# Reordering a fused projection stage: queries, values, keys, with the value stores between them

**Profiler page.** The page is one execution under the profiler, slowest core; times in us unless marked ns, Lnnn a source line. Parts: engine busy times, 40 slices in busy tenths (PEclk is TensorE's granted clock), DMA queues, the critical chain, the costliest instruction groups (busy, mean ns, idle before and its releaser), DMA issues.

```text
span 1440.1 us, 24830 instructions
## 1 busy us (share of the span) xinstructions
PE 1277.1 (89%) x8247; PEld 897.4 (62%) x8296; DVE 801.6 (56%) x1572; ACT 607.0 (42%) x938; POOL 394.8 (27%) x560
## 2 busy tenths in 40 slices
PE   6779696969696958859998998999998899999998
PEld 5758585858585856624443443444443588888887
DVE  5543453535353526858886887888884333333332
ACT  5343433333233312026665665666666523222222
POOL 2242313131313133132222222222222232322332
PEclk9999898989898988969999999999999999999999
DMA  7011202020202025593544455464400101111100
GB/s 263 1 47 32 70 4 70 8 66 8 66 8 66 8 75 106 77 118 54 82 69 69 68 88 84 68 98 67 68 17 24 34 19 28 29 29 29 29 0 29
DMA packets 90213, 78.32 MB, mean 54 GB/s; under 512 B 27904, under 2 KB 79104, under 8 KB 89856
## 3 DMA queue, kind: packets, MB, share of 16 engines
q1 hardware_dynamic: 90112, 76.98, 26.7%
HBM read 47.19 MB, written 29.36 MB: 53 GB/s over the span
## 4 chain that ended last, share of the span: by engine, by line
PE 71%; issue 11%; POOL 5%; DVE 5%; ACT 3%; DMA 2%; SPq 2%; POOLq 0%; DVEq 0%; ACTq 0%
PE big L507 20%; PE bank L531 13%; PE bank L1661 10%; PE bank L1629 9%; PE big L1646 9%; PE bank L507 6%; DVE part_mx L1341 2%; PE bank L488 2%; DMA v_groups<-va 2%; POOL part_l L854 2%; ACT PT L1102 1%; PE bank L1626 1%; DVE X L1279 1%; POOL gT_l L651 1%; SPq L732 1%
## 5 line engine op out<-in xcount | busy, mean ns | idle before, releaser
L1341 DVE TENSOR_REDUCE part_mx<-bank 128x1 f32<-128x512 f32 (+2 forms) x576 | 365.6, 685 | 92.5 <-PE bank L1629 90.7
L1102 ACT ACTIVATE PT<-big 128x1024 f32<-128x1024 f32 (+3 forms) x384 | 298.8, 809 | 238.9 <-PE big L1646 235.9
L1629 PE MATMUL bank<-K,Q 96*128 96x128 bf16 (+2 forms) x1280 | 202.3, 267 | 12.3 <-DVE part_mx L1341 3.8
L1646 PE MATMUL big<-Q,K 99*128 99x512 bf16 (+3 forms) x768 | 190.3, 332 | 21.5 <-issue 17.6
L926 POOL TENSOR_SCALAR_AFFINE_SELECT PT<-PT 128x256 f32<-128x256 f32 x256 | 103.1, 405 | 351.8 <-ACT PT L1102 349.1
L579 ACT ACTIVATE silu<-big 128x512 f32<-128x512 f32 x128 | 76.4, 597 | 289.6 <-PE big L507 280.3
L1629 PEld LDWEIGHTS bank<-K,Q 96*128 96x128 bf16 x1280 | 100.9, 99 | 140.9 <-DVE part_mx L1341 80.3
L1661 PE MATMUL bank<-PT,Vg 128*32 128x512 f32 (+3 forms) x1536 | 166.0, 504 | 1.5 <-ACT PT L1102 1.3
L531 PE MATMUL bank<-wd_h,gT_h 128*128 128x256 f32 x512 | 150.6, 294 | 12.3 <-ACT va L1037 11.9
L651 POOL TENSOR_TENSOR gT_l<-silu,gT_h 128x512 fp32r<-128x512 f32 x64 | 84.6, 1322 | 256.2 <-ACT gT_h L585 256.2
L531 PE MATMUL bank<-wd_l,gT_h 128*128 128x256 f32 x512 | 146.7, 287 | 0.0
(11 more groups left out here) (213 smaller groups left out, 2136.4 us busy)
## 6 DMA issues: line engine op xcount, KB each, us to landing
Q<-q_parts SPq DMA_DIRECT2D x192, 64.0 KB, 4.8
K<-k_parts SPq DMA_DIRECT2D x96, 128.0 KB, 5.4
v_groups<-va SPq DMA_DIRECT2D x32, 256.0 KB, 2.4
Vg<-v_groups SPq DMA_DIRECT2D x16, 512.0 KB, 8.1
X<-in_x SPq DMA_DIRECT2D x8, 512.0 KB, 9.6
o_groups<-Lg SPq DMA_DIRECT2D x16, 256.0 KB, 2.1
o_in<-o_groups SPq DMA_DIRECT2D x32, 128.0 KB, 2.5
out<-X SPq DMA_DIRECT2D x8, 512.0 KB, 2.9
```

Source lines behind the costliest of these rows:

```text
L1102: act.activation(PT[:, h0:h0 + 2, 0:w], st[:, :, 0:w], ACT.Exp, scale=SCALE).then_inc(p_done.sem, 1)
L1341: dve.tensor_reduce(part_mx[:, g % 2, col:col + (nh - 1) * CT + 1:CT, slot], s, AX.X, ALU.max).then_inc(ring_free.sem, 1)
L1629: last = pe.matmul(s[:, j * nk * P:(j + 1) * nk * P], Q[g][0:PARTS, qt // CT, h0 + j, qt % CT * P:(qt % CT + 1) * P], K[g][0:PARTS, h0 + j ...
L1646: last = pe.matmul(big[pair][:, j * CW:j * CW + w], K[g][0:ROWS, h, kb * P:(kb + 1) * P], Q[g][0:ROWS, qc, h, CW - w:CW], start=True, stop ...
```

**Timings so far.**

- median of 3 runs: 1440.82 us (1439.72 to 1442.26)
- the profiled execution's own time: 1441.83 us
- its span: 1440.1 us
- busy, share of the span: TensorE 89%, VectorE 56%, ScalarE 42%, GpSimd 27%
- mean granted clock of TensorE: 0.950

**Task.**

```
x = x + 0.5 * ffn(layernorm(x))              # ffn: (silu(x Wg) * (x Wu)) Wd, hidden 1024
x = x + attn(layernorm(x))
x = x + 0.5 * ffn(layernorm(x))

attn(x):  q, k, v = x Wq, x Wk, x Wv
  mem   = sum over 4 memories of w[m] * (s(q) mem[m]) / clip(s(q) norm[m])    # s = elu + 1, w = softmax of the means
  local = causal softmax attention of 16 heads, 16 wide
  out   = (g * mem + (1 - g) * local) Wo
```

**Change tried.** In iterations 1 to 7 TensorE projects the values at slice 5 and the keys at slice 6; keys and queries now share two banks, values have the other two. ScalarE copies the value tiles at slices 5 and 6 and splits the keys at slice 7; VectorE's part of the keys moves to slice 7, its statistics of the next chunk from slice 4 to 2 and its norm from 6 to 5; GpSimd makes the keys' last parts after the loop. SyncE stores the values between the query parts and the key parts. The transpose then waits for the keys' last rest, the down products for the value copies. The eight products of the memories with the output weights move into slices 0 to 3 of iteration 1. The rows of ones are filled once into a small buffer, written to DRAM at the start, and copied from there into each group's keys by a DMA of SyncE; each group's first `scores2` waits for its own. TensorE's wait for the mask moves behind the tail's fourth memory tile. The first group's max rows are issued by ScalarE. The last chunk keeps its order.

```diff
--- before.py
+++ after.py
@@ -663,13 +666,13 @@
 def qk_bank(k, o):
-    return tail_bank[o] if k == LAST else main_bank[(o + 2) % 4]
+    return tail_bank[o] if k == LAST else main_bank[2 + o % 2]
...
 def v_bank(k, t):
-    at = tail_bank[t // 2] if k == LAST else main_bank[2 + t // 2]
+    at = tail_bank[t // 2] if k == LAST else main_bank[t // 2]
     return at[:, (t % 2) * D:(t % 2 + 1) * D]
@@ -712,6 +723,9 @@
     sp.dma_start(nrm_raw[:, :, :], norms).then_inc(w_in["small"], 16)
+    sp.wait_ge(ones_ok, 1)
+    for r in range(ROWS - PARTS):
+        sp.dma_start(ones_dram[r, :].rearrange("(p n) -> p n", p=P), ones_b[:, :]).then_inc(ones_out, 16)
     sp.dma_start(gate_sb[:, :], gate.partition_broadcast(P)).then_inc(w_in["small"], 16)
@@ -725,17 +739,33 @@
         b, cc = k // 2, k % 2
-        for o in range(2 * DK):
...
+        def parts(o):
             dst = q_parts if o < DK else k_parts
...
                              part[s][:, o % 2, :]).then_inc(part_out[o % 2].sem, 16)
-        for t in range(CT):
-            sp.wait_ge(v_free.sem, v_free.after(k * CT + t))
-            sp.dma_start(v_dram[b, :, :, cc * CT + t, :].rearrange("g p e -> p g e"),
-                         va[:, t % 2, :, :].rearrange("p (g h) e -> p g (h e)", g=GROUPS)
-                         ).then_inc(va_out[t % 2].sem, 16)
...
+        def values():
+            for t in range(CT):
+                sp.wait_ge(v_free.sem, v_free.after(k * CT + t))
+                sp.dma_start(v_dram[b, :, :, cc * CT + t, :].rearrange("g p e -> p g e"),
+                             va[:, t % 2, :, :].rearrange("p (g h) e -> p g (h e)", g=GROUPS)
+                             ).then_inc(va_out[t % 2].sem, 16)
...
+        parts(0)
+        parts(1)
+        if k < LAST:
+            values()
+        parts(2)
+        parts(3)
+        if k == LAST:
+            values()
...
+    def ones_rows(g):
...
+        sp.dma_start(K[g][PARTS:ROWS, :, :].rearrange("r h k -> r (h k)"), ones_dram).then_inc(k_ones[g], 16)
@@ -752,18 +782,21 @@
+    sp.wait_ge(ones_out, 16 * (ROWS - PARTS))
     for k in range(LAST):
...
     load(0, 0)
+    ones_rows(0)
     project_chunk(LAST)
...
     load(0, 1)
+    ones_rows(1)
@@ -793,8 +818,8 @@
             if not (last and g == GROUPS - 1):
-                max_rows(*after_groups(b, g, 1), 0)
-                max_rows(*after_groups(b, g, 1), 1)
+                max_rows(sp, *after_groups(b, g, 1), 0)
+                max_rows(sp, *after_groups(b, g, 1), 1)
             if last and g == GROUPS - 1:
@@ -806,8 +831,8 @@
     load(0, 2)
-    max_rows(0, 0, 0)
-    max_rows(0, 0, 1)
+    ones_rows(2)
+    ones_rows(3)
     with sp.Fori(0, B - 1) as b:
@@ -862,23 +888,23 @@
         k = c - 1
-        if k == 0:
-            pool.wait_ge(mwo_ready.sem, mwo_ready.after(DK * MEM - 1))
-            pool.memset(va[:, :, :, HD:VW], 1.0).then_inc(va_ones, 1)
         if k >= 0:
...
             pool_lo(pool, ffn1, c, j)
+            if k == 0 and j == 4:
+                pool.wait_ge(mwo_ready.sem, mwo_ready.after(DK * MEM - 1))
+                pool.memset(va[:, :, :, HD:VW], 1.0).then_inc(va_ones, 1)
             if k >= 0 and j == 4:
...
                 sig_lo(k, 1)
-            if j == 5 and c < LAST:
+            if j == 2 and c < LAST:
                 pool_rstd(pool, ln_f, c + 1)
-            if k >= 0 and j == 6:
-                part_lo(k, 2)
-                part_lo(k, 3)
+        if k >= 0:
+            part_lo(k, 2)
+            part_lo(k, 3)
@@ -888,24 +914,12 @@
     pool.wait_ge(mask_ok, 2)
-    pool.memset(K[0][PARTS:ROWS, :, :], 1.0).then_inc(k_ones, 1)
-    pool.wait_ge(k_ones, 1)
     part_lo(LAST, 0)
...
     part_lo(LAST, 3)
-    for t in part_out + va_out:
-        pool.wait_ge(t.sem, t.after(2 * CHUNKS - 1))
-    pool.wait_ge(raw_turned.sem, raw_turned.after(CHUNKS - 1))
-    pool.memset(K[1][PARTS:ROWS, :, :], 1.0).then_inc(k_ones, 1)
...
-    def late_ones():
-        pool.wait_ge(am_done.sem, am_done.after(2 * B * BT - 1))
-        for g in (2, 3):
-            pool.memset(K[g][PARTS:ROWS, :, :], 1.0).then_inc(k_ones, 1)
...
     def core_maxrows(b, g, i, done):
@@ -1058,20 +1071,20 @@
                 weights(j)
+            if k == 0 and j < CT:
+                memories_wo(j)
             if k >= 0:
...
                 elif j == 5:
+                    values(k, (0, 1))
+                elif j == 6:
+                    values(k, (2, 3))
+                elif j == 7:
                     keys(k)
-                elif j == 6:
-                    values(k, (0, 1))
-                elif j == 7:
-                    values(k, (2, 3))
         act_hi(act, ffn1, c, FK - 1)
-        if c == 0:
-            memories_wo()
         if k >= 0:
@@ -1118,6 +1131,8 @@
+    max_rows(act, 0, 0, 0)
+    max_rows(act, 0, 0, 1)
     act.wait_ge(am_done.sem, am_done.after(2 * B * BT - 1))
@@ -1309,18 +1324,18 @@
                 queries(k)
-            if k >= 0 and j == 5:
-                low(k, 2)
-                low(k, 3)
-            if j == 4 and c < LAST:
+            if k == 0 and j < CT:
+                memories_wo(j)
+            if j == 2 and c < LAST:
                 dve.wait_ge(*(x1_in, 16) if c == 0 else (xr_in, 16 * (CHUNKS - 2)))
                 dve_stats(dve, ln_f, c + 1, c + 1)
-            if j == 6 and c < LAST:
+            if j == 5 and c < LAST:
                 if k >= 0:
...
                 dve_norm(dve, ln_f, c + 1, c + 1)
-        if c == 0:
-            memories_wo()
+            if k >= 0 and j == 7:
+                low(k, 2)
+                low(k, 3)
         if c < LAST:
@@ -1446,16 +1461,15 @@
-    def memories_wo():
+    def memories_wo(j):
         pe.wait_ge(sp_lo, 2)
-        for i in range(DK * MEM):
+        for i in (2 * j, 2 * j + 1):
             dk, m = i // MEM, i % MEM
             pe.wait_ge(mwo_lo.sem, mwo_lo.after(i - 2))
-            products(pe, main_bank[2 + i % 2][:, 0:D], memTs, wos,
+            products(pe, main_bank[i % 2][:, 0:D], memTs, wos,
                      lambda a, k: a[:, m, k, dk * P:(dk + 1) * P],
                      lambda a, k: a[:, k, :], DK).then_inc(mwo_ready.sem, 1)
-        pe.wait_ge(mwo_lo.sem, mwo_lo.after(DK * MEM - 1))
@@ -1473,7 +1487,7 @@
         for t in range(CT):
-            if t % 2 == 0:
+            if k == LAST and t % 2 == 0:
                 pe.wait_ge(rest_done.sem, rest_done.after(k * 4 + t // 2))
@@ -1481,7 +1495,10 @@
-        pe.wait_ge(rest_done.sem, rest_done.after(k * 4 + 2))
+        if k == LAST:
+            pe.wait_ge(rest_done.sem, rest_done.after(k * 4 + 2))
+        else:
+            pe.wait_ge(v_free.sem, v_free.after(k * CT + 1))
         pe.wait_ge(sl_done.sem, sl_done.after(k * DK + 1))
@@ -1540,21 +1559,25 @@
             if k >= 0 and j == 4:
+                if k == 0:
+                    pe.wait_ge(sp_lo, 6)
                 queries(k)
             if k >= 0 and j == 5:
+                if k == 0:
+                    pe.wait_ge(mwo_lo.sem, mwo_lo.after(DK * MEM - 1))
                 if c >= 3:
                     added(mb, m0 + 3)
+                values(k)
+            if k >= 0 and j == 6:
+                pe.wait_ge(rest_done.sem, rest_done.after(k * 4 + 1))
+                pe.wait_ge(sf_done.sem, sf_done.after(k * DK + 1))
                 keys(k)
-            if k >= 0 and j == 6:
-                values(k)
             if k >= 0 and j == 7:
...
             pe.wait_ge(wd_lo, 2)
-            memories_wo()
-            pe.wait_ge(sp_lo, 6)
         if k >= 0:
-            pe.wait_ge(v_free.sem, v_free.after(k * CT + CT - 1))
+            pe.wait_ge(rest_done.sem, rest_done.after(k * 4 + 3))
         if c < LAST:
@@ -1562,7 +1585,7 @@
                 pe.wait_ge(*(rawT_done.sem, rawT_done.after(k)) if t else
-                           (rest_done.sem, rest_done.after(k * 4 + 3)))
+                           (v_free.sem, v_free.after(k * CT + CT - 1)))
             pe_down(pe, ffn1, c, t, down_bank(t))
@@ -1583,6 +1606,7 @@
         memory_tile(B - 2, CT + 3)
+        pe.wait_ge(mask_ok, 2)
         start(START[:EARLY])
@@ -1638,6 +1662,8 @@
         G = b * GROUPS + g
+        if i % NQ == 0 and pair == 0:
+            pe.wait_ge(k_ones[g], 16)
         if i % NQ in FIRST_QUAD and pair == 0:
```

More of the change, by code:

```diff
@@ L273, in build @@
         v_dram = nc.dram_tensor("v_groups", [B, GROUPS, P, BT, GH * VW], F32, kind="Internal").ap()
+        ones_dram = nc.dram_tensor("ones_rows", [ROWS - PARTS, GH * S], BF16, kind="Internal").ap()
         o_dram = nc.dram_tensor("o_groups", [B, GROUPS, P, BT, GH * HD], F32, kind="Internal").ap()
@@ L282, in build @@
         ident_b = sb("ident_b", [P, P], BF16)
+        ones_b = sb("ones_b", [P, GH * S // P], BF16)
         mean_w = sb("mean_w", [P, P])
@@ L431, in build @@
         stack_in = [Tally(sem(f"stack_in{g}"), 0, 16 * 19) for g in range(GROUPS)]
-        k_ones = sem("k_ones")
+        k_ones = [sem(f"k_ones{g}") for g in range(GROUPS)]
```

(29 more changed lines are left out.)

**Predicted.** Bound by queue order: value stores behind key parts on SyncE stop TensorE some 11.9 us seven times. Savings 60 + 7 + 2.6 + 11 = 80.6 from 1441.83 give 1361.2, or 1360 us against the median; range 1343 to 1378.

**Effect.** Change in run time: -5.5%.

The changed kernel takes 1361.13 us (median of 4, 1358.83 to 1364.47) against 1441.46 beside it, a ratio of 0.9446 with a 95% interval of 0.9423 to 0.9469. The forecast was 1360. The profiled execution of the changed kernel took 1364.47 us, the longest of its four, with a span of 1362.7 against 1440.1.

The account below looks back on a forecast made before the run.

Parts of the forecast that it names:

- The stage, 60: Fused stage, iterations 1 to 7: TensorE's stop before the transpose falls from 11.9 to 3.4 us, saving 60 us.
- the store's landing as the only bound: Fused stage: ScalarE's third value copy starts 2.55 us after the store's issue, and the transpose's release follows from it.
- The clock, nothing taken back: TensorE after the 3.4 us stops: its clock still falls to 0.50, so no gain is counted.
- The rival in which it stays up: TensorE's clock stays up after the short stops, giving back 12 us: 1348 us, chance 0.1.
- Memories times wo, 7: Iteration 0 ends at 53 instead of 65.9, iteration 1 pays 5.7 us for the moved products: 7 us saved.
- Mask, ones, rows: 2.6 and 11: Mask wait moved and key ones by DMA save 2.6 us at the tail; ScalarE's max rows save 11 at core start.
- the price of the ones written at the start: Kernel start, SyncE's queue ahead of weights: costs nothing if the weights are early, 1.4 us if one is late.
- held for GpSimd's whole run: Fused stage: VectorE's norm waits for GpSimd's run and ends at 370.9, costing 5 us: 1365 us, chance 0.12.
- The key chain: Fused stage: keys wait as long as values did, only the other 20.6 us remain: 1420 us, chance 0.03.
- The core start: Start of the core: max rows or group 3's load land late, the 11 us are lost: 1371 us, chance 0.11.
- The slower rival: Fused stage: each us of later store landing costs 7 us; a 16 us landing gives 1454 us, chance 0.02.

Follow-up runs that it names:

- the stores put first: The changed kernel with SyncE's first two value stores ahead of the two low query parts: 1360.59 us.
- the two fastest kernels: The changed kernel with GpSimd's query parts ahead of its fifth low half, 1335.62 us; that plus sixth low half, norm and ones buffer moved, 1324.30 us.

**Why the prediction was right, and where its terms were off.**

**The stage, 60.** Right in mechanism, 65.7 alone. The stop was put at 3.4 us and is 2.8 (3.04 without the slower products): the two rests end 0.4 us earlier than worked out (332.86 here is 372.87 there), and the memory norms a little later. The step that named the store's landing as the only bound was incomplete: GpSimd's sixth low half was as late, as the stores put first showed.

**The clock, nothing taken back.** Right: in the profiled execution it fell behind every stop of 2.8 us, and of the 13.2 us that it cost before, 11.3 stayed in the time. The rival in which it stays up falls for this change, and its mechanism is shown at stops of 0.83 us, where some 2 us an iteration come back.

**Memories times wo, 7.** 7.0 by the medians, 3.5 by the traces. The low half ended at 44.34, where 44.5 was worked out, but the down products at 55.1 and not at 53: what was not foreseen is the half clock behind the two short waits for the low halves. The prediction counted the norm ahead of slices 6 and 7 as a help there; with the norm behind slice 6's product the low half ends at 41.0, the clock stays up, and iteration 0 is 3.5 us shorter.

**Mask, ones, rows: 2.6 and 11.** The stops went as worked out: TensorE passes to the scores without the 11.06 us of the earlier trace rows, and the rows alone are worth 10.6; the tail is 3.5 us shorter (63.2 from the last stop of the stage to the row-max product that waits for `mx_rest`, 66.7 before). But the part as a whole gave 4.7 alone and 5.9 on top of the stage (1374.07 to 1368.14). The step that failed is the price of the ones written at the start, "nothing as long as the weights are early, 1.4 us if one is late": it looked at queues and left out where their buffer lies. Its 64 bytes took back 5 to 6 us of the 8 that are missing; the other 2 to 3 stay open (by the traces of these two executions the part gave 8.3, not 5.9). That the sum still met 1361 is luck: 6 us too little for the stage, 8 too much here.

**The rivals.** The norm was not held for GpSimd's whole run, as that rival had it (to 370.9 on the time scale of before): it ended at 367.29, where the forecast let it end by 367.5, because the two engines took turns, one instruction each. It cost nothing in the steady iterations, since ScalarE asks for the product behind it only at 330.42, 2.5 us after that product's end. The Trainium skill, SBUF — State Buffer, Who interferes with whom, says that of a VectorE instruction in a two-port mode and GpSimd the one that starts first keeps the shared port pair for its whole instruction and the other blocks. Four norms of this size took 1.38 us beside an idle GpSimd (iteration 1 of the kernel with the norm at slice 6) and 5.06 beside its run, which agrees. The key chain did not take the value chain's place: its stop is 2.8 us, not 11.9. The core start did not stay: ScalarE's second rows landed in 5.6 to 6.5 us beside the load of group 2, the same rows issued by SyncE behind that load in 7.7 to 8.5 (the kernel with the first rows on SyncE again). The Trainium skill, Trainium Kernel Development and Optimization, Key Constraints, says that several issuers only save issue time. Here the rows on the other queue also landed some 2 us sooner. The slower rival's price was measured, its landing of 14 us never came.

**What to carry to other kernels.**

Look for what stands in a queue between a transfer and the one that needs it, and follow the chain to the second-latest input of each step: here two chains ended within 0.25 us, and only moving both gave the next 25 us, about half of them from the clock. An idle stretch just ahead of a busy run on an engine (9.29 us on GpSimd) is room to reorder. A new small buffer goes to the end, or gets a size that moves the operands behind it by a step that was measured to cost nothing, here 256 bytes.

**What the runs showed of the hardware that was not expected.**

- Operands of float32 products shifted by 64 bytes: 0.2308 instead of 0.2271 us a product of 512 columns, 0.38% of the kernel before; shifted by 256, nothing at 512 columns. Which operand it is, and what 128 would do, was not tried.
- TensorE's clock behind the seven stops for `rest` in each kernel: in nine kernels with stops of 2.6 to 4.1 us it fell behind 58 of 63 (0.56 to 0.80 over the next 7 us); the five at 1.00 lie in five different kernels, four times the first stop and once the second. Behind all 14 stops of 0.64 to 1.26 us in the two fastest kernels it stayed at 1.00. For stops of the same 2.8 us the fall lasted about 3.3 us (7 x 0.24 x 2) or 6. In iteration 0 it fell behind two waits of 0.9 and 0.6 us in six kernels and not in a seventh. What decides in these cases was not found.
- VectorE's norms beside a run of GpSimd took turns with it: four norms took as long as four GpSimd instructions (5.06 us), not as long as the run of six (7.5 us).
